# Interleaving the gate and up products of a mixture-of-experts tile and taking its down product one tile later

**Trace summary.** How to read it: one execution, slowest core, us unless ns; L and a number is a source line. 1 busy time by engine, 2 the same in 40 slices (tenths; PEclk the granted TensorE clock), 3 DMA queues, 4 the chain that set the end, 5 groups by cost and what they waited for, 6 DMA issues and landing times.

```text
span 7106.3 us, 112400 instructions
## 1 busy us (share of the span) xinstructions
PE 6601.5 (93%) x38900; PEld 5854.3 (82%) x38901; DVE 2197.0 (31%) x4146; ACT 2048.4 (29%) x3839; POOL 1926.7 (27%) x1907
## 2 busy tenths in 40 slices
PE   0666799988999999999999999999999999999998
PEld 0555678877888888888888888888888888888887
DVE  3777853521112221223222223132232313233121
ACT  2444432222222222223222223232232323233221
POOL 1433322255542222222222222222222222222221
PEclk9877899999999999999999999999999999999999
DMA  1222242223223332334333334343434435344222
GB/s 56 71 74 81 74 136 59 51 64 73 48 59 94 92 94 59 95 95 127 94 95 93 93 95 119 71 127 76 113 102 117 129 63 165 95 127 130 59 57 56
DMA packets 235016, 635.55 MB, mean 89 GB/s; under 512 B 45454, under 2 KB 45456, under 8 KB 234960
## 3 DMA queue, kind: packets, MB, share of 16 engines
q0 software_dynamic: 135888, 387.30, 25.4%
q1 hardware_dynamic: 99072, 247.62, 9.7%
HBM read 424.46 MB, written 210.34 MB: 89 GB/s over the span
## 4 chain that ended last, share of the span: by engine, by line
PE 78%; issue 7%; DVE 5%; POOL 5%; DMA 3%; ACT 1%; POOLq 0%; DVEq 0%; ACTq 0%
PE bank L1013 24%; PE bank L1015 24%; PE bank L1014 24%; PE bank L1008 4%; POOL slots L459 3%; DMA out_dram<-row_out,idx_s 3%; PE bank L1097 2%; DVE w_raw L646 1%; ACT w_hi L493 1%; DVE w_lo L664 1%; POOL scr L394 0%; DVE w_raw L732 0%; DVE amax L727 0%; POOL w_raw L365 0%; PE bank L1037 0%
## 5 line engine op out<-in xcount | busy, mean ns | idle before, releaser
L1013 PE MATMUL bank<-w_hi,xT_hi 128*128 128x256 f32 (+1 forms) x8528 | 2807.7, 329 | 165.1 <-DVE xT_lo L750 153.3
L1014 PE MATMUL bank<-w_lo,xT_hi 128*128 128x256 f32 (+1 forms) x8528 | 2771.6, 325 | 0.0
L1015 PE MATMUL bank<-w_hi,xT_lo 128*128 128x256 f32 (+1 forms) x8528 | 2770.2, 325 | 0.0
L1013 PEld LDWEIGHTS bank<-w_hi,xT_hi 128*128 128x128 f32 x8528 | 1634.4, 192 | 315.1 <-DVE xT_lo L750 103.9
L1014 PEld LDWEIGHTS bank<-w_lo,xT_hi 128*128 128x128 f32 x8528 | 1635.5, 192 | 139.3
L1015 PEld LDWEIGHTS bank<-w_hi,xT_lo 128*128 128x128 f32 x8528 | 1633.1, 192 | 130.4
L418 POOL DMA_INDIRECT out_dram<-row_out,idx_s x334 | 608.1, 1821 | 2356.8 <-ACT row_out L600 2257.5
L790 DVE TENSOR_TENSOR hid<-bank,silu 128x256 f32<-128x256 f32 x668 | 279.9, 419 | 2975.2 <-PE bank L1015 2975.0
L1013 PE MATMUL bank<-w_hi,hT_hi 128*128 128x512 f32 x2672 | 1077.5, 403 | 0.0
L1015 PE MATMUL bank<-w_hi,hT_lo 128*128 128x512 f32 x2672 | 1047.5, 392 | 0.0
L1014 PE MATMUL bank<-w_lo,hT_hi 128*128 128x512 f32 x2672 | 1044.8, 391 | 0.0
(11 more groups left out here) (173 smaller groups left out, 4234.3 us busy)
## 6 DMA issues: line engine op xcount, KB each, us to landing
w_raw<-in_L_ffn_w_gate_dram SPq DMA_DIRECT2D x32, 2048.0 KB, 9.2
w_raw<-in_L_ffn_w_up_dram SPq DMA_DIRECT2D x32, 2048.0 KB, 11.9
w_raw<-in_L_ffn_w_down_dram SPq DMA_DIRECT2D x32, 2048.0 KB, 13.3
tokens<-scr POOLq DMA_DIRECT2D x33, 512.0 KB, 4.8
w_raw<-in_ctx_dram SPq DMA_DIRECT2D x32, 512.0 KB, 4.7
w_raw<-in_x_dram SPq DMA_DIRECT2D x32, 512.0 KB, 3.5
out_dram<-row_out POOLq DMA_DIRECT2D x32, 512.0 KB, 3.1
idx_g<-slots POOLq DMA_DIRECT2D x337, 1.0 KB, 3.5
```

Of the source, the lines that this page charges most:

```text
L1013: pe.matmul(dst, xs[0], ws[0], start=first, stop=False)
L1014: pe.matmul(dst, xs[0], ws[1], start=False, stop=False)
L1015: return pe.matmul(dst, xs[1], ws[0], start=False, stop=last)
```

**Old kernel.**

| what | value |
|---|---|
| time, median of 3 runs | 7110.75 us (7108.4 to 7114.97) |
| span of the profiled execution | 7106.3 us |
| TensorE busy | 6601.5 us, 93% of the span |
| ScalarE, VectorE, GpSimd busy | 29%, 31%, 27% |
| TensorE waits for gathered rows, all tiles | 77.7 us, 32 times |
| granted TensorE clock from 2100 us on | 1.00 |
| busy TensorE between 3000 and 5000 us | 2000.0 of 2000.0 us |
| splitting one of 12 parts of a weight set, ScalarE | 1.051 us (median) |

**Computes.**

```python
x = x + _L0_xattn_ref(_layernorm(x), ctx)          # stage A
h = _layernorm(x)                                  # T = 4096 rows, H = 1024
# scores, groups, top 8 of 32 experts per token, weights tkw
xs = jnp.repeat(h, K, axis=0)[sort_idx]            # rows sorted by expert
gate = jax.lax.ragged_dot(xs, w_gate, group_sizes) # w_gate: (32, 1024, 512)
up = jax.lax.ragged_dot(xs, w_up, group_sizes)
down = jax.lax.ragged_dot(jax.nn.silu(gate) * up, w_down, group_sizes)
routed = (down[unsort].reshape(T, K, H) * tkw[..., None]).sum(axis=1)
shared = jax.nn.silu(h @ sw_gate) * (h @ sw_up) @ sw_down
return x + routed + shared
```

**Modification.**

- Gate and up products are interleaved: for each of 8 blocks of the depth, three matmuls into the gate's bank and three into the up's, all of 512 columns. The two pieces of 256 columns are gone, and each weight part is waited for by itself, so semaphores of the splits become one per matrix.
- TensorE takes, in tile t: gate and up of t, the transposes of the gathered rows of t+1, the down product of t-1, and then all four transposes of the hidden rows of t. A last down product stands behind the loop.
- ScalarE writes the output rows of t-1 in tile t, after the splits of gate and up where t is the last tile of a set.
- silu, hidden product and hidden splits are of the whole 512 columns; the down weights are split one tile later.
- The GpSimd step of a tile is not edited.

```diff
@@ scalar
-            def tile(it, n):
+            def rows_out(t, k, before):
+
+                act.wait_ge(s_down, t * 2 + 1)
+                act.wait_ge(s_idx_s[k], before + 16)
+                after(act, s_add[k], before)
+                for c in range(2):
+                    act.wait_ge(s_down, t * 2 + (c + 1))
+                    act.activation(row_out_t[k][:, c * 512:(c + 1) * 512], bank[6 + c][:], ACT.Copy,
+                                   scale=idx_s[k][:, 1:2].bitcast(F32)).then_inc(s_y, 1)
+
+            def tile(it, n, first=False):
...
+                act.wait_ge(s_up, t + 1)
...
                 act.activation(silu[:], bank[2][:], ACT.Silu).then_inc(s_silu, 1)
...
                 gathered_hi(t + 1)
                 with act.If(last > 0):
-                    split_hi(1, set_no * 16 + 32)
-                    act.wait_ge(s_down, t * 2 + 2)
-                    split_hi(2, set_no * 16 + 32)
...
+                    for s in range(PARTS):
+                        for c in range(2):
+                            split_hi(c, set_no * 16 + 32, [s])
+                if not first:
+                    if n == 0:
+                        rows_out(t - 1, 1, it * 16 - 16)
+                    else:
+                        rows_out(t - 1, 0, it * 16)
+                hidden_hi(t)
+                if not first:
+                    with act.If(ended > 0):
+                        split_hi(2, ended_set * 16 + 32)
@@ vector
...
-                for u in range(2):
-                    cols = slice(256 * u, 256 * u + 256)
-                    v.wait_ge(s_up, t * 2 + (u + 1))
-                    v.tensor_tensor(hid[:, cols], bank[3 + u][:, 0:256], silu[:, cols], ALU.mult).then_inc(s_h, 1)
...
+                v.tensor_tensor(hid[:], bank[3][:], silu[:], ALU.mult).then_inc(s_h, 1)
                 gathered_lo(t + 1)
...
+                hidden_lo(t)
@@ tensor
+            def down(t, set_no):
+
+                pe.wait_ge(s_hlo, t + 1)
+                pe.wait_ge(s_wlo[2], set_no * PARTS + PARTS)
+                if not (isinstance(t, int) and t == 0):
+                    pe.wait_ge(s_y, t * 2)
+                hi, lo = w_of(2, H)
+                for h in range(2):
+                    cols = slice(512 * h, 512 * h + 512)
+                    for m in range(IB):
+                        last = products(bank[6 + h][:], (hT_hi[:, m, :], hT_lo[:, m, :]),
+                                        (hi[:, m, cols], lo[:, m, cols]), m == 0, m == IB - 1)
+                    last.then_inc(s_down, 1)
...
-                pe.wait_ge(s_wlo, set_no * (3 * PARTS) + 1 * PARTS)
-                hi, lo = w_of(0, I)
+                gate, up = w_of(0, I), w_of(1, I)
                 for k in range(KB):
-                    last = products(bank[2][:], (xT_hi[:, k, :], xT_lo[:, k, :]), (hi[:, k, :], lo[:, k, :]), k == 0, k == KB - 1)
-                last.then_inc(s_gate, 1)
...
-                for u in range(2):
-                    cols = slice(256 * u, 256 * u + 256)
-                    for k in range(KB):
-                        if u == 1 and k == KB - 2:
-                            hidden(0)
-                        last = products(bank[3 + u][:, 0:256], (xT_hi[:, k, :], xT_lo[:, k, :]),
-                                        (hi[:, k, cols], lo[:, k, cols]), k == 0, k == KB - 1)
-                    last.then_inc(s_up, 1)
+                    x_k = (xT_hi[:, k, :], xT_lo[:, k, :])
+                    for c, (hi, lo) in enumerate((gate, up)):
+                        if k % (KB // PARTS) == 0:
+                            pe.wait_ge(s_wlo[c], set_no * PARTS + k // (KB // PARTS) + 1)
+                        last = products(bank[2 + c][:], x_k, (hi[:, k, :], lo[:, k, :]), k == 0, k == KB - 1)
+                last.then_inc(s_up, 1)
 
                 gathered(1 - n, t + 1, it * 16 + (16 + 16 * n))
-                hidden(1)
...
+                if not first:
+                    down(t - 1, down_set)
+                hidden(t)
```

More of the change, by code:

```diff
@@ L81, in xattn_moe_program @@
         tile_row = sb("tile_row", [1, 2, MT], I32)
-        pairs_i = sb("pairs_i", [P, 1], I32)
+        last_pair_i = sb("last_pair_i", [P, 1], I32)
         sel_e = sb("sel_e", [P, TT * E], BF16)
@@ L169, in xattn_moe_program @@
         s_raw = [sem(f"s_raw{c}") for c in range(3)]
-        s_whi = sem("s_whi")
-        s_wlo = sem("s_wlo")
+        s_whi = [sem(f"s_whi{c}") for c in range(3)]
+        s_wlo = [sem(f"s_wlo{c}") for c in range(3)]
         s_idx_g = [sem("s_idx_g0"), sem("s_idx_g1")]
@@ L178, in xattn_moe_program @@
         s_xlo = sem("s_xlo")
-        s_gate = sem("s_gate")
         s_up = sem("s_up")
@@ L306, in _ @@
                     else:
-                        sp.wait_ge(s_wlo, PARTS * (3 * (s - 1) + c + 1))
+                        sp.wait_ge(s_wlo[c], PARTS * s)
                     if c < 2:
@@ L313, in _ @@
                 for c, src in enumerate((w_gate, w_up, w_down)):
-                    sp.wait_ge(s_wlo, e * (3 * PARTS) + PARTS * (3 * (SH - 1) + c + 1))
+                    sp.wait_ge(s_wlo[c], e * PARTS + PARTS * SH)
                     rows = src.rearrange("e k n -> (e k) n")[bass.ds(e * src.shape[1], src.shape[1]), :]
@@ L465, in _ @@
             pool.wait_ge(s_slot_st, 16 * TOPK * TT)
-            pairs = pool.value_load(pairs_i[0:1, 0:1], min_val=SHT // 2 + 1, max_val=NT // 2)
+            last_pair = pool.value_load(last_pair_i[0:1, 0:1], min_val=SHT // 2, max_val=NT // 2 - 1)
             with pool.Fori(SHT // 2 - 2, NT // 2) as it:
-                with pool.If(it < pairs):
+                with pool.If(it < last_pair + 1):
                     for n in range(2):
@@ L471, in _ @@
             for s, more in ((s_add[0], 0), (s_add[1], 0), (s_idx_g[0], 32), (s_idx_g[1], 16), (s_idx_s[0], 16), (s_idx_s[1], 16), (s_gath[0], 16), (s_gath[1], 16)):
-                pool.wait_ge(s, pairs * 16 + more)
+                pool.wait_ge(s, last_pair * 16 + (16 + more))
                 pool.sem_inc(s_passed)
@@ L484, in split_hi @@
                     part = slice(s * CP, (s + 1) * CP)
-                    act.activation(w_hi[:, c, part], w_raw[:, c, part], ACT.Copy).then_inc(s_whi, 1)
+                    act.activation(w_hi[:, c, part], w_raw[:, c, part], ACT.Copy).then_inc(s_whi[c], 1)
             def context_hi(t, h):
@@ L570, in _, with hidden_hi @@
             gathered_hi(0)
-            def tile(it, n):
+            def hidden_hi(t):
+                act.wait_ge(s_hT, t + 1)
+                after(act, s_down, t * 2)
+                act.activation(hT_hi[:], v3(bank[5][:], IB, P), ACT.Copy).then_inc(s_hhi, 1)
+            def rows_out(t, k, before):
[7 more added lines that the diff above has]
+            def tile(it, n, first=False):
                 t = it * 2 + n
@@ L586, in tile @@
-                act.wait_ge(s_up, t * 2 + 2)
+                if not first:
+                    ended = act.value_load(tile_row[0:1, 1, bass.ds(t - 1, 1)], min_val=0, max_val=1)
+                    ended_set = act.value_load(tile_row[0:1, 0, bass.ds(t - 1, 1)], min_val=0, max_val=NE - 1)
+                act.wait_ge(s_up, t + 1)
+                if not first:
+                    act.wait_ge(s_h, t)
+                act.activation(silu[:], bank[2][:], ACT.Silu).then_inc(s_silu, 1)
                 gathered_hi(t + 1)
@@ L603, in _ @@
-            with act.Fori(0, SHT // 2) as it:
+                    for s in range(PARTS):
[7 more added lines that the diff above has]
+                hidden_hi(t)
+                if not first:
+                    with act.If(ended > 0):
+                        split_hi(2, ended_set * 16 + 32)
@@ L604, in _ @@
+            tile(0, 0, first=True)
+            tile(0, 1)
+            tile(1, 0)
+            tile(1, 1)
+            with act.Fori(1, SHT // 2 - 1) as before:
                 for n in range(2):
-                    tile(it, n)
+                    tile(before + 1, n)
             act.wait_ge(s_meta, 16)
-            pairs = act.value_load(pairs_i[0:1, 0:1], min_val=SHT // 2 + 1, max_val=NT // 2)
-            with act.Fori(SHT // 2, NT // 2) as it:
-                with act.If(it < pairs):
+            last_pair = act.value_load(last_pair_i[0:1, 0:1], min_val=SHT // 2, max_val=NT // 2 - 1)
@@ L610, in _ @@
+            with act.Fori(SHT // 2 - 1, NT // 2 - 1) as before:
+                with act.If(before < last_pair):
                     for n in range(2):
-                        tile(it, n)
+                        tile(before + 1, n)
+            rows_out(last_pair * 2 + 1, 1, last_pair * 16)
         @block.vector
@@ L655, in split_lo @@
                     part = slice(s * CP, (s + 1) * CP)
-                    v.wait_ge(s_whi, before + (c * PARTS + s + 1))
-                    v.tensor_tensor(w_lo[:, c, part], w_raw[:, c, part], w_hi[:, c, part].bitcast(F32), ALU.subtract).then_inc(s_wlo, 1)
+                    v.wait_ge(s_whi[c], before + (s + 1))
```

(102 more changed lines are left out.)

6 lines of the change are left out of this document (removed).

**Effect.** The edit cost 25.3% of the run time.

| kernel | time, us | against before |
|---|---|---|
| before | 7112.5 median | 1 |
| changed | 8916.7 median (8883.1 to 8923.9) | 1.253 (95% interval 1.251 to 1.255) |

The account below looks back on a forecast made before the run. The prediction took a one-tile loop from down product through scatter, landing and gather back to the down product to bound the kernel: 7111 + 850 + 350 + 150 = about 8460 us, between 8200 and 8720 us.

Parts of the forecast that it names:

- main mechanism: Late down product with GpSimd's order unchanged closes a one-tile loop through scatter, landing and gather; 2.8 us more over 302 tiles, 850 us.
- the price of a change of weights: At each of 32 weight changes ScalarE splits eight parts (8.4 us) before evicting rows, delaying the loop some 5 us: 150 us.
- The loop in an ordinary tile: From down product to down product: 13.85 us to the landed gather plus 6.44 us on TensorE, 20.3 us, taken as 20.8.
- What the shorter products save: On TensorE, one 512-column piece saves 0.31 us a tile, about 0.35 with fewer switches; alone some 110 us over 334 tiles.
- The lower clock: Longer idle stretches of TensorE may lower the granted clock, 0.97 where it idled some 10% of the time; no time added.
- The stretch where the slots are built: In 32 tiles eight small scatters and two copies, about 11 us, lie inside the loop: 31.4 us a tile, 350 us more.
- The rival: Gather arrives within TensorE's 11.3 us, the loop doesn't bind, only shorter products count: 7000 us; faster by over 0.2% given 0.05.

**Why the prediction held in its mechanism and missed in its size.**

The forecast was 8460 us (8200 to 8720) and the changed kernel took 8916.7 us, 1.253 times before. Direction and main mechanism held; the size missed. The step that failed is the price of a change of weights: put at 5 us each, 150 us in all, it was 16.4 us each, some 500 us, because landings beside the weight loads and a lower clock after the long wait were left out of the sum.

**Main cause, shown.** The down product of a tile now runs after the next tile's gate and up. GpSimd scatters a tile's output rows, waits for the landing, and only then gathers the rows that TensorE must transpose ahead of the next down product. With the down product late, this became a loop of one tile: down product, eviction, scatter, landing, gather, transposes, down product. With only GpSimd's scatter moved by a tile as well, and everything else as changed, the kernel took 7031.3 us, 0.989 of before, and TensorE's waits for gathered rows fell from 1570.7 to 83.3 us. The late down product is thus harmful only together with GpSimd's unchanged order.

**The loop in an ordinary tile: right.** It was summed from rows of before as 13.85 us from the end of a down product to the landed gather, plus 6.44 us of transposes and down product, 20.3 us, and taken as 20.8. In the trace two following tiles took 20.92 and 20.62 us, and the median of the 115 later tiles under 21 us is 20.5 us. The wait of TensorE in them was 2.99 and 2.71 us.

**What the shorter products save: right.** One product of 512 columns instead of two of 256 was to save 0.31 to 0.35 us a tile. With the scatter moved as well, where TensorE's work sets the pace, the median tile takes 17.67 us instead of 17.97, 0.30 us less. In the changed kernel itself the saving only lengthens the wait.

**A change of weights: the term that failed.** It was put at 5 us, ScalarE's eight splits ahead of the output rows, 150 us for 32 of them. Measured over 31 changes, the three intervals about one sum to 77.9 us on average, 16.4 us more than three ordinary tiles of 20.5 us, some 500 us in all. In the one read here they are 24.1, 29.7 and 24.9 us. GpSimd through such a change, in the changed kernel:

```profile
5133.10 1.63 POOL L417 DMA_INDIRECT out_dram<-row_out,idx_s  x1 [10.96 <-ACT row_out L584]
...
5157.21 2.05 POOL L417 DMA_INDIRECT out_dram<-row_out,idx_s  x1 [14.12 <-ACT row_out L584]
5168.91 0.58 POOL L390 DMA_DIRECT2D idx_s<-slots  x1 [9.66 <-DMA out_dram<-row_out,idx_s]
5169.80 1.00 POOL L393 DMA_INDIRECT scr<-tokens,idx_g  x1 [0.30 <-issue]
...
5186.90 1.63 POOL L417 DMA_INDIRECT out_dram<-row_out,idx_s  x1 [15.51 <-ACT row_out L584]
```

Read it by distances. From the first scatter to the second pass 24.1 us, 3.6 us more than in an ordinary tile: the splits, which the forecast had. Then the landing: 11.70 us from 5157.21 to 5168.91 instead of 7.08 in the ordinary tile. SyncE had just issued 4 MB of new gate and up weights, and later the down weights:

```profile
5156.80 0.39 SPq L315 DMA_DIRECT2D w_raw<-in_L_ffn_w_gate_dram  x1
5157.78 0.39 SPq L315 DMA_DIRECT2D w_raw<-in_L_ffn_w_up_dram  x1
5192.30 0.39 SPq L315 DMA_DIRECT2D w_raw<-in_L_ffn_w_down_dram  x1
```

TensorE through the same change:

```profile
5175.87 1.97 PE L1026 MATMUL bank<-ident,scr 128*128 128x128 f32 x8 [12.14 <-DMA scr<-tokens,idx_g]
...
5185.15 0.60 PE L1102 MATMUL bank<-ident,hid 128*128 128x128 f32 x4
...
5201.61 1.97 PE L1026 MATMUL bank<-ident,scr 128*128 128x128 f32 x8 [4.97 <-DMA scr<-tokens,idx_g]
...
5210.00 0.60 PE L1102 MATMUL bank<-ident,hid 128*128 128x128 f32 x4
```

The gather took 6.07 us to the first transpose instead of 4.34, and after 12.14 us of idling transposes and down product took 9.28 us instead of 6.41. The next gather, issued at 5195.28 beside the down weights, took 6.33 us to the first transpose, and transposes and down product 8.39 us. So of the 17.2 us that this change costs over three ordinary tiles the splits are 3.6 us, the later landings 8.3 us (4.6, 1.7 and 2.0) and the slower transposes and down products 4.9 us (2.9 and 2.0). Before the change the longest wait of GpSimd for a landing was 9.7 us too, but TensorE didn't feel it, as a tile of slack lay behind it; with the scatter moved as well, landings took up to 11.2 us and only one of the last 278 tiles was over 21 us. Once a loop binds, such a delay counts in full. With an eighth of the gate and up weights and a quarter of the down weights loaded, and nothing else edited, the kernel took 8620.2 us in one run: the collision of scatter and gather with the weight loads, with what follows from it, costs some 297 of the 1804 us, about 280 of them at the 31 changes, 9.0 us each. The forecast had nothing for it. With the rows evicted ahead of the splits it took 8815.2 us: the splits' delay is 102 us, 3.3 us each. That is the one part of the term that was priced, at 5 us.

By the Trainium skill, "DMA: Bandwidth & Descriptors", the section SWDGE vs HWDGE vs iDMA, transfers issued by GpSimd and those issued by SyncE feed different internal queues of the same DMA engines, and the engine goes round between them. The trace fits this, without showing the queues: neither kind held the other up altogether, and the scatter above took 65% longer beside the loads (11.70 against 7.08 us).

**The lower clock: named, but put at nothing in the sum.** Where TensorE waited for gathered rows the granted clock fell in part of the tiles. The changed kernel in one tile of the slots' stretch and two later ones (window, its length, PE busy, granted clock, DMA share, GB/s):

```profile
1900.00:1910.00 10.00, 10.00 (x45) 1.00 0.34 53
1910.00:1920.00 10.00, 0.22 (x1) 0.77 0.02 1
1920.00:1930.00 10.00, 6.82 (x22) 0.55 0.16 53
4121.00:4143.00 22.00, 19.74 (x87) 0.92 0.23 48
4682.00:4702.00 20.00, 17.67 (x84) 1.00 0.26 53
```

After 12.97 idle microseconds (up to 1923.18) the transposes and the start of the down product run at about the half of the clock, 1.2 instead of 2.4 GHz (granted 0.55 from 1920 to 1930 us), and they lie on the loop. By the Trainium skill, "TensorE: Matmul & The Clock Gate", section The HAM clock gate, the clock has these two states and idleness leads to the lower one; the trace agrees. An ordinary tile with the drop takes about 22 us instead of 20.5. With eight more matmuls of 512 columns in the wait the kernel took 8798.8 us, 118 us less, and the tiles of 22 to 23 us fell from 37 to 2: more work made it faster. That is what such a filler gives back, and it lies in the ordinary tiles; the three tiles about a change of weights stayed at 77.5 us. What the clock costs in the long waits that the filler doesn't fill no run measured by itself.

**The stretch where the slots are built: nearly right.** Eight small scatters and two copies lie in the loop there; 31.4 us a tile and 350 us in all were forecast. Measured were 33 us and 410 us. The missing part is in sight, though no run priced it: transposes and down product took 9.18 and 7.87 us in two tiles there, instead of 6.41.

**The bill.** Of 1804 us the forecast had 1350. Nothing was forecast for the first scatter, which comes 19 us later. The first 21 tiles were to add 59 us and added 53; the slots' stretch adds 60 us to the forecast. The last 278 tiles were to add some 930 us and added 1322. Of these 390 us more, some 325 lie at the 31 changes of weights (about 475 us over tiles of 20.8 us, where 150 were forecast) and some 60 in the other 186 tiles, which took 21.14 us on average where 20.8 were forecast; the filler brought these to 20.60. Of the 16.4 us of a change 9.0 went with the smaller loads and 3.8 with the rows ahead of the splits, each in a run of its own. That the two add up was not tested; the 3.6 us left would fit the slower transposes and down products, 4.9 us in the change read above.

**The rival.** That the gather might land within the 11.3 us of gate, up and hidden transposes, for 7000 us, did not come about: TensorE waited for it 332 times.

**What the change could have brought.** With the down product in its own tile behind the interleaved gate and up the kernel took 7875.2 us, since TensorE waited in each tile for the hidden parts (485.3 and 173.2 us in all). With the down product late but the old pieces it took 8877.1 us. Only the late down product with GpSimd's scatter as late gained, 1.1%.

**What to carry to other kernels.**

When a stage is moved one step later, follow each of its consumers, and the next input of the stage's own engine, around to the stage again: an engine that handles both output and input strictly in order closes a loop, and its length against the engine's own work decides, here 20.5 against 17.7 us. Once such a loop binds, don't price it by the ordinary step alone: every stray delay that slack used to absorb (a landing beside a weight load, splits ahead of an eviction, a lower clock after a wait) is paid in full, and here these made about a third of the loss (the last 278 tiles took 6321 us, 622 more than at 20.5 us each). The cure was to move the consumer by the same step.

**What the runs showed of the hardware.**

- Waits of a similar length did not all lower the clock: in an ordinary tile after 2.97 us (at 5145.82) transposes and down product ran at the full pace, and after 2.26 us (at 4133.98) the transposes took 1.95 instead of 1.09 us and the first products came 0.43 instead of 0.23 us apart.
- Added matmuls shortened the run: 334 times 1.8 us of products that nobody reads made it 118 us shorter, as they lay in a wait and the granted clock over 3000 to 5000 us rose from 0.93 to 0.96.
- A scatter-add of 128 rows of 4 KB landed after 6.2 us (median), and after up to 11.0 us beside weight loads; with loads of an eighth (a quarter for the down weights) the longest was 8.1 us.
